# Turning x on VectorE and ScalarE in an attention kernel with a feed-forward part

### What does this kernel compute?

```python
def attention(text, features, Wq, bq, Wk, bk):
    Q = einsum('btx,dx->btd', text, Wq) + bq
    K = einsum('bpx,dx->bpd', features, Wk) + bk
    attn = softmax(einsum('btd,bpd->btp', Q, K) / sqrt(512), axis=-1)
    return einsum('btp,bpd->btd', attn, features)

x = x + attention(layernorm(x), ctx, Wq, bq, Wk, bk)       # ctx: (32, 1500, 512)
x = x + einsum('bsi,io->bso', layernorm(x), sign) * softplus(scale)
```

### What was edited?

For x of step 2 and later, VectorE turns the normalised x (all 128 partitions, 512 columns) in 32x32 blocks, and 16 copies of ScalarE move the blocks to the quadrants of partitions where the queries want them. The four transposes by TensorE and the copy from PSUM stay only for x of the steps 0 and 1. GpSimd clears `xn` at the start, since the rows between the batches are now read. The tile `ones` now lies in `probs`, and the instructions that keep TensorE busy after the setup use `ident` in its place.

```diff
         glog = sb("glog", [128, 1])
         softplus = sb("softplus", [128, 1])
         unused = sb("unused", [128, 1])
-        ones = sb("ones", [128, 128])
         ident = sb("ident", [128, 128])
         minus_half = sb("minus_half", [128, 1])
         eps = sb("eps", [128, 1])
         x_norm = sb("x_norm", [128, D])
         x_res = sb("x_res", [128, D])
         xn = sb("xn", [128, D])
+
+        xn_turned = sb("xn_turned", [128, C, QUADS, QUAD])
         xnT = sb("xnT", [128, C, 2, T])
         crow = [sb(f"crow{i}", [128, 1]) for i in range(2)]
 
...
         rsum = sb("rsum", [128, 1])
         rinv = sb("rinv", [128, 1])
         probs = sb("probs", [128, KT_N, 128])
+
+        ones = probs[:, 0, :]
 
         cprod = probs[:, 0:D // 128, :].rearrange("p k c -> p (k c)")
         probsT = sb("probsT", [128, KT_N, R])
...
 
         @block.gpsimd
         def _(pool):
-            nc.gpsimd.memset(ones[:], 1.0).then_inc(consts_ready, 1)
+            nc.gpsimd.memset(ones, 1.0).then_inc(consts_ready, 1)
             nc.gpsimd.memset(x_norm[:], 0.0).then_inc(x_zeroed, 1)
             nc.gpsimd.memset(x_res[:], 0.0).then_inc(x_zeroed, 1)
+
+            nc.gpsimd.memset(xn[:], 0.0).then_inc(xn_cleared, 1)
             nc.gpsimd.memset(ident[:], 0.0).then_inc(ident_zero, 1)
             nc.gpsimd.memset(minus_half[:], -0.5).then_inc(consts_ready, 1)
             nc.gpsimd.memset(eps[:], EPS).then_inc(consts_ready, 1)
...
                 act.wait_ge(xT_full, p + 1)
                 copy(xnT[:, :, :, :], bank[:, :].rearrange("p (c b h) -> p c b h", c=C, b=2)[
                     :, :, :, 0:T]).then_inc(xT_copied, 1)
+
+            def x_to_quadrants(p):
+                act.wait_ge(xn_turned_ready, p - 1)
+                for i in range(QUADS):
+                    b, t = i // 2, i % 2 * QUAD
+                    n = min(QUAD, T - t)
+                    for f in range(QUADS):
+                        copy(xnT[QUAD * f:QUAD * (f + 1), :, b, t:t + n],
+                             xn_turned[QUAD * i:QUAD * (i + 1), :, f, 0:n]).then_inc(x_spread, 1)
 
             def first_q_spread(yc):
                 act.wait_ge(first_q_copied, yc + 1)
...
                 copy(signs_high[:, c, :], signs[c][:, :]).then_inc(signs_high_ready, 1)
 
             def step(p, par, half):
-                if is_first(p) or is_second(p):
+                if is_first(p):
                     x_copy(p + 1, bank_a)
-                if not is_first(p):
+                else:
                     y_high(p - 1)
                 exps(p)
                 if not (is_first(p) or is_last(p)):
...
                     probs_copy(p, g)
                 if is_first(p):
                     q_spread_two(p + 1)
-                elif not is_last(p, 1):
-                    x_copy(p + 2, bank_c)
                 if not is_last(p):
                     q_spread_odd(p + 1)
+                if not is_last(p, 1):
+                    x_to_quadrants(p + 2)
 
             over_steps(act, step)
             for c in range(C):
...
 
             def x_normalise(p):
                 dve.wait_ge(xrstd_ready, p + 1)
-                if not is_first(p):
-                    dve.wait_ge(xT_full, p)
+                if isinstance(p, int) and p <= 2:
+                    dve.wait_ge(xT_full, p) if p else dve.wait_ge(xn_cleared, 1)
+                else:
+                    dve.wait_ge(xn_turned_ready, p - 2)
                 nc.vector.tensor_scalar(xn[0:R, :], x_norm[0:R, :], xmv[0:R, 0:1], xrstd[0:R, :],
                                         ALU.subtract, ALU.mult).then_inc(xn_ready, 1)
+
+            def x_turn(p):
+                dve.wait_ge(xn_ready, p + 1)
+                if not (isinstance(p, int) and p <= 2):
+                    dve.wait_ge(x_spread, (p - 2) * (QUADS * QUADS))
+                nc.vector.transpose(xn_turned[:, :, :, :].rearrange("p c f r -> p (c f) r"),
+                                    xn[:, :].rearrange("p (c r) -> p c r", r=QUAD)).then_inc(xn_turned_ready, 1)
 
 
             FIRST_Q = (bank_c, attended, bank_a, bank_b)
...
                 softmax_bias(p, par)
                 if not (first or is_last(p, 1)):
                     x_normalise(p + 2)
+                    x_turn(p + 2)
                 if first:
                     dve.wait_ge(signs_high_ready, C)
                     for c in range(C):
...
                     turns(*nxt, (5, 6))
                 if first:
                     x_normalise(2)
+                    x_turn(2)
                 if not last:
                     turns(*nxt, (7,))
                 if not is_last(p, 1):
...
                 mm.then_inc(yT_full, 1)
 
             def queries(p):
-                pe.wait_ge(xT_copied, p + 1)
+                if is_second(p):
+                    pe.wait_ge(xT_copied, 2)
+                else:
+                    pe.wait_ge(x_spread, (p - 1) * (QUADS * QUADS))
                 for yc in range(C):
                     for xc in range(C):
                         mm = pe.matmul(bank_c[:, yc * 2 * T:(yc + 1) * 2 * T], wqk[:, xc, yc * 128:(yc + 1) * 128],
...
                                    stop=(c == C - 1))
                 mm.then_inc(ffn_full, 1)
 
-            def keep_warm(bank, times):
+            def keep_warm(bank, times, what):
                 for _ in range(times):
-                    pe.matmul(bank[:, 0:128], ones[:, :], ones[:, :], start=True, stop=True)
+                    pe.matmul(bank[:, 0:128], what[:, :], what[:, :], start=True, stop=True)
 
             pe.wait_ge(consts_ready, 1)
-            keep_warm(bank_a, 14)
+            keep_warm(bank_a, 14, ones)
             for dc in range(C):
                 if dc == C - 1:
                     transpose_x(0, bank_a)
...
             pe.wait_ge(acc_q_ready, C)
             pe.wait_ge(first_q_copied, 2)
             pe.matmul(attended[:, :], ones[:, :], acc_q, start=True, stop=True).then_inc(crep_full, 1)
-            keep_warm(scores[:, 0, :], 5)
+            keep_warm(scores[:, 0, :], 5, ident)
             pe.wait_ge(psum_set, 1)
 
             def step(p, par, half):
                 first, last = is_first(p), is_last(p)
                 score(p)
-                if first or is_second(p):
-                    transpose_x(p + 1, bank_a)
+                if first:
+                    transpose_x(1, bank_a)
                 if not first:
                     transpose_y(p - 1)
                 if not last:
                     queries(p + 1)
                 if not first:
                     feed_forward(p - 1)
-                if not (first or is_last(p, 1)):
-
-                    pe.wait_ge(q_copied, p + 1)
-                    transpose_x(p + 2, bank_c)
                 transpose_probs(p)
                 attend(p, par)
 
             over_steps(pe, step)
             p = STEPS - 1
-            keep_warm(bank_b, 9)
+            keep_warm(bank_b, 9, ident)
             pe.wait_ge(x1n_ready, p + 1)
             for c in range(C):
                 pe.transpose(scores[:, c, 0:R], x1n[0:R, c * 128:(c + 1) * 128], ident[0:R, 0:R]).then_inc(last_y_full, 1)
```

More of the change, by code:

```diff
@@ L167, in xattn_ffn_kernel @@
         xn_ready = sem("xn_ready")
+        xn_cleared = sem("xn_cleared")
+        xn_turned_ready = sem("xn_turned_ready")
+        x_spread = sem("x_spread")
         crow_ready = sem("crow_ready")
```

### Where does the old version spend its time?

How to read it: one execution, slowest core, us unless ns; L and a number is a source line. 1 busy time by engine, 2 the same in 40 slices (tenths; PEclk the granted TensorE clock), 3 DMA queues, 4 the chain that set the end, 5 groups by cost and what they waited for, 6 DMA issues and landing times.

```text
span 508.0 us, 14379 instructions
## 1 busy us (share of the span) xinstructions
PE 500.9 (99%) x6000; PEld 291.6 (57%) x6000; DVE 367.7 (72%) x638; ACT 179.9 (35%) x376; POOL 29.5 (6%) x91
## 2 busy tenths in 40 slices
PE   9999999999999999999999999999999999999997
PEld 6655473745647365574736557473655747365544
DVE  2998968686695977769597777959676794957523
ACT  3386044250623516061351606135160613416030
POOL 1100100101000010100001010000101000000000
PEclk9999999999999999999999999999999999999999
DMA  8996937639183673918367391836739193680000
GB/s 286 414 396 232 382 153 287 257 143 406 42 355 159 244 305 109 424 53 355 158 250 299 107 425 54 363 150 254 295 115 419 55 370 148 248 284 20 21 19 19
DMA packets 22310, 115.27 MB, mean 227 GB/s; under 512 B 3481, under 2 KB 3705, under 8 KB 9993
## 3 DMA queue, kind: packets, MB, share of 16 engines
q1 hardware_dynamic: 21846, 114.81, 58.0%
q10 hardware_dynamic: 432, 0.00, 0.0%
HBM read 111.13 MB, written 3.67 MB: 226 GB/s over the span
## 4 chain that ended last, share of the span: by engine, by line
PE 91%; DVE 1%; ACT 0%; issue 0%
PE attended L749 33%; PE scores L770 31%; PE bank_c L714 11%; PE bank_a L780 3%; PE scores L734 3%; PE bank_a L781 3%; PE bank_a L784 3%; PE bank_b L707 2%; PE bank_b L734 1%; PE bank_c L701 1%; DVE turned L460 0%; PE bank_a L701 0%; ACT xnT L345 0%; ACT x1nT_high L345 0%; DVE x L529 0%
## 5 line engine op out<-in xcount | busy, mean ns | idle before, releaser
L444 DVE STREAM_TRANSPOSE turned<-keys 128x768 f32<-128x768 f32 x240 | 216.2, 949 | 4.5 <-DMA keys<-in_ctx 1.8
L770 PE MATMUL scores<-turned,qT 32*56 32x384 f32 (+1 forms) x4096 | 169.9, 478 | 0.3
L749 PE MATMUL attended<-keys,probsT 125*56 125x512 f32 x768 | 168.2, 594 | 0.0
L770 PEld LDWEIGHTS scores<-turned,qT 32*56 32x56 f32 x4096 | 97.2, 124 | 74.7 <-issue 31.4
L749 PEld LDWEIGHTS attended<-keys,probsT 125*56 125x56 f32 x768 | 51.1, 130 | 104.8 <-issue 103.0
L345 ACT ACTIVATE qT<-qT 32x448 f32<-32x448 f32 (+2 forms) x182 | 95.8, 526 | 10.9 <-DVE qT L502 5.0
L345 ACT ACTIVATE x1nT_high<-bank_b 128x480 fp32r<-128x480 f32 x15 | 8.6, 571 | 220.2 <-PE bank_b L707 220.2
L509 DVE TENSOR_REDUCE gmax<-scores 120x4 f32<-120x1536 f32 x16 | 28.1, 1758 | 49.6 <-PE scores L770 49.6
L714 PE MATMUL bank_c<-xnT,wqk 128*128 128x112 f32 x480 | 56.3, 275 | 1.8 <-issue 0.9
L714 PEld LDWEIGHTS bank_c<-xnT,wqk 128*128 128x128 f32 x480 | 54.8, 192 | 2.3 <-ACT xnT L345 1.3
L377 ACT ACTIVATE probs<-scores,ebias 120x512 f32<-120x512 f32 x48 | 32.5, 685 | 21.1 <-DVE ebias L516 21.1
(11 more groups left out here) (112 smaller groups left out, 305.4 us busy)
## 6 DMA issues: line engine op xcount, KB each, us to landing
keys<-in_ctx SPq DMA_DIRECT2D x95, 1024.0 KB, 8.0
x_norm<-in_x SPq DMA_DIRECT2D x32, 112.0 KB
x_res<-in_x SPq DMA_DIRECT2D x32, 112.0 KB
out<-x1n SPq DMA_DIRECT2D x30, 112.0 KB
keys<-in_L_xattn_Wk SPq DMA_DIRECT2D x2, 512.0 KB, 5.5
keys<-in_L_xattn_Wq SPq DMA_DIRECT2D x2, 512.0 KB, 6.8
keys<-in_ctx SPq DMA_DIRECT2D x1, 896.0 KB
probsT<-in_L_ffn_sign SPq DMA_DIRECT2D x2, 256.0 KB, 20.4
```

What stands on the lines that cost most here:

```text
L444: nc.vector.transpose(turned[:, j, :, :, :].rearrange("p b k c -> p (b k) c"), keys[par][:, :, :, QUAD * j:QUAD * (j + 1)].rearrange("p b ...
L749: mm = pe.matmul(attended[b * HALF:b * HALF + T, :], probsT[0:Q, k, b * HALF:b * HALF + T], keys[par][0:Q, b, k, :], start=(k == 0), stop= ...
L770: mm = pe.matmul(columns[b * HALF:b * HALF + T, :, 0:n], qT[rows, (j - i) % QUADS, j // QUADS, b, :], turned[rows, j, b, :, 0:n], start=(j ...
```

### How long did it take before?

| quantity | before |
|---|---|
| median of 3 runs | 509.81 us (508.62 to 510.84) |
| profiled execution, its own time | 509.81 us |
| its span | 508.0 us |
| granted TensorE clock | 0.999 |
| TensorE busy | 500.9 us, 99% |
| VectorE busy | 367.7 us, 72% |
| ScalarE busy | 179.9 us, 35% |
| all waits of TensorE | 3.8 us, of them 0.9 us (2 times, longest 0.6) in the queries for `xnT` of ScalarE |
| ScalarE idle ahead of its copy of turned y | 220.2 us in 15 steps, 15.64 us in the step that begins near 265 us |
| ScalarE's copy of x, 128x448 | 0.56 us each |

### What was predicted before the run?

TensorE, busy 99% of the span, was taken to bound the kernel. Savings of 5.3 us in thirteen steps and about 0.8 us in the second step sum to 6.1 us: 503.7 us, range 502.0 to 506.3.

### Did it help?

Faster: a run takes 1.1% less time than it did.

| quantity | before | after |
|---|---|---|
| median | 509.89 us (4 runs, 508.62 to 510.84) | 504.31 us (4 runs, 503.26 to 504.65) |
| ratio to before | 1 | 0.9889, 95% interval 0.9862 to 0.9915 |
| profiled execution, its span | 509.81 us, 508.0 us | 504.19 us, 502.4 us |
| one step of the loop, mean of steps 4 to 13 | 29.59 us | 29.17 us |

The kernel became faster by 5.58 us (509.89 - 504.31), 1.1%. The granted clock of TensorE was 1.0.

A forecast was written before the change was run, and what follows sets the result against it.

The forecast's parts named there:

- Main cause: Four transposes of x leave TensorE's gapless queue: 0.41 us off each of thirteen loop-kind steps, 5.3 us.
- The turn on VectorE is free in the loop: One 128x512 turn, about 0.68 us, ahead of the low part of y, mostly taken from VectorE's idle time, not reaching TensorE.
- The 16 copies on ScalarE are free: 16 copies at about 0.3 us, less one of 0.56 us: 4.3 us a step, in idle time, not reaching TensorE.
- The second step of the kernel, step 1: Beyond the loop-kind saving, it loses its own four transposes and a wait for ScalarE's copy of x: about 0.8 us.
- The other side: If VectorE's turn with its wait took 2.8 us, low part of y ends 0.6 us late: about 513 us; slower 0.04.

### Why was the prediction right, and wrong in one step?

**Main cause: right.** The prediction said that TensorE's instructions follow one another without a gap, so that the 0.41 us of the four transposes of x come off each step. The step of the loop went from 29.59 to 29.17 us. With four transposes put back into each of steps 1 to 13, which read constants and feed nothing, and with all the added work kept, the step was 29.59 us again and the kernel took 509.97 us against 509.99 us for the kernel before, measured beside it (ratio 0.9999, interval 0.9989 to 1.0009). So the gain of 5.58 us is in the main TensorE's own time for these transposes: thirteen sets at 0.42 us are 5.5 us. In the loop nothing came from the copy out of PSUM that went with them.

**The turn on VectorE is free in the loop: right.** The estimate, between the times for 256 and 768 elements, was 0.68 us; it took 712 ns. It puts off the low part of y by 0.76 us, and that still ends 1.63 us before TensorE uses it (276.83 and 278.46 us). The rest went into the 0.68 us that VectorE had idled ahead of the bias of the queries: that bias starts 1.79 us after the normalising of x begins, before (279.94 - 278.15) and after (276.78 - 274.99). With turn and copies left out altogether the step stayed at 29.17 us.

**The 16 copies on ScalarE are free: right.** They were put at 0.3 us each and took 280 ns (96 elements) and 307 ns (128 elements), 4.70 us a step. They end 10.8 us before their reader starts. Less the one copy of 0.56 us that went, the forecast's own figures give 4.2 us and not its 4.3 us; measured, it is 4.1 us.

**The second step of the kernel, step 1: wrong.** The prediction gave step 1 the 0.41 us of the loop kind and 0.8 us for its own transposes and its wait for ScalarE's copy, 1.2 us in all, and said that neither addition should reach TensorE. Step 1 gave 0.29 us. The part for the transposes and the wait came out: without its scores, step 1 became 1.31 us shorter (the wait was 0.22 us; the longer one of 0.63 us is in step 0 and stayed). What failed is the claim that the additions reach TensorE nowhere. The scores of step 1 took 11.51 us in place of 10.49 us, 1.02 us longer, because they waited for the last turned block of the context. In step 0 VectorE begins with the context of step 1 only when it lands, and has no idle time behind it until these scores are done; only about 0.1 us was in hand. The turn of x stands among those blocks and puts them off by 0.76 us, in a trace where the context was also 0.38 us later. With turn and copies left out and the context as late, the scores took 10.81 us: 0.70 us of the 1.02 us is the price of the turn, and 0.32 us belongs to the later context. The context came later in each of the four traces other than that of the kernel before, by 0.21 to 0.73 us; why is open. The step was priced by the slack of a step in the middle of the loop. There, in the kernel before, the last turned block is done 7.5 us after the scores that read it begin (272.68 - 265.21), but in step 1 only 9.5 us after (65.21 - 55.67).

**A small term not in the sum.** Steps 2 and 3, the first two passes of the loop, took 1.52 us more than two ordinary steps before (60.70 - 2 x 29.59) and 1.24 us more after (59.58 - 2 x 29.17), which gave 0.28 us. Part of it is listed as a wait for which the profile names nothing ("issue"): 0.90 us before, 0.66 us after. Step 1 thus missed by 0.9 us, this gave 0.3 us back, and the step's 0.42 in place of 0.41 us gave 0.1 us: 6.1 us forecast, 5.6 us measured. That the total came so close is in part luck, as nearly half of the miss in step 1 was made good by terms that were not forecast.

**The other side.** A turn of 2.8 us was said to lead to about 513 us. By its own terms, 0.6 less 0.41 us in thirteen steps, it is 2.5 us and at most about 512.3 us. The turn took 0.71 us, and no run had a longer one.

A rule read without the profile would have kept the transposes where they were. The Trainium skill, VectorE: DVE Perf Modes, sections The three transpose paths and Rules for kernel authors, says that VectorE turns only within 32x32 blocks, and names TensorE for a 128x128 transpose when PSUM will do as the place to put it. The first half agrees with this case: the blocks need 16 copies, 4.70 us, to reach their partitions. The choice does not follow here. Taken alone the new way is far dearer, 0.71 us of VectorE and 4.70 us of ScalarE against 0.41 us of TensorE, and still the kernel is faster, because in the loop only TensorE's time was on the path.

### What carries over to other kernels?

Where one engine's queue has no gap, an operation taken out of it is worth its share of the queue's time, even if the others pay over ten times as much for it in idle time. Read the slack of the others at the place where the new work stands, from the timeline, not from their busy share. Do this for the first steps separately: they have other limits (here the first loads) than a step in the middle, and a wait there can take back what two steps give (1.02 us against 0.42 us a step).

### What did the runs show of the hardware that was not expected?

The first two passes of the loop (steps 2 and 3) cost more than two ordinary steps, by an amount that differs from kernel to kernel: 1.52 us before, 1.24 us after, 3.14 us with four transposes put back into each of steps 1 to 13 (148.86 - 86.54 - 2 x 29.59), 1.38 us with the turn and the 16 copies left out, 0.83 us with VectorE's first turn cut from 512 to 32 columns. The profile lists only part of this as waits of TensorE for "issue": 0.90, 0.66, 1.83, 0.50 us and none; the rest is matmuls that follow one another more slowly. Each is from one profile, so it isn't known how much of this belongs to the kernel and how much to the single run, and the cause stays open. Between the smallest and the largest lie 2.3 us, two fifths of the whole gain studied here, so a difference of a microsecond between two single profiles should not be read as an effect of the edit unless the rows show where it arises.
